# One-pass graph attention: the 0/1 matrices move from GpSimd to VectorE, and more messages to ScalarE

### What does this kernel compute?

```python
def _L0_gnn_ref(x, edge_attr, W_src, W_dst, att_src, att_dst, bias, ...):
    N, E, IN_DIM, HEADS, OUT_DIM, N_GRAPHS = (3125, 50000, 256, 4, 64, 8)
    HC = HEADS * OUT_DIM
    src, dst = (edge_index[0], edge_index[1])
    n = x.shape[0]
    h_src = (x @ W_src).reshape(n, HEADS, OUT_DIM)
    h_dst = (x @ W_dst).reshape(n, HEADS, OUT_DIM)
    a_src = jnp.einsum('nhc,hc->nh', h_src, att_src)
    a_dst = jnp.einsum('nhc,hc->nh', h_dst, att_dst)
    e = a_src[src] + a_dst[dst]
    e = jnp.where(e > 0, e, NEG_SLOPE * e)
    m = jax.ops.segment_max(e, dst, num_segments=n)
    p = jnp.exp(e - m[dst])
    denom = jax.ops.segment_sum(p, dst, num_segments=n)
    alpha = p / jnp.maximum(denom[dst], 1e-16)
    msg = alpha[:, :, None] * h_src[src]
    out = jax.ops.segment_sum(msg, dst, num_segments=n).reshape(n, HC) + bias
    ...
```

### Which lines change?

VectorE makes all eight 0/1 matrices of a group in one comparison (`shape`), straight from the sorted records, and `local` and its copy are gone; GpSimd has only the gathers. `PARTS` has one part, so VectorE makes the messages of tiles 0 and 1, and ScalarE those of tiles 2 to 7. ScalarE's step has a new order: the transposed matrices are taken before the source terms are collected, the transposed source terms (`sources`) are copied ahead of the exponential, and the exponential of the correction comes between the messages of the first two tiles and of the last four. `top` has the head outside the tile, so that the masking product reads it in order. TensorE transposes the source terms one tile earlier in its step.

```diff
--- before.py
+++ after.py
@@ -876,7 +876,6 @@
         TA = U * TH
         Q = 2 * TH
         tbi, tbx = ph.sb("tbi", [P, ET], I32), ph.sb("tbx", [P, ET + 1])
-        local = ph.sb("local", [P, NS, U])
         idx = ph.sb("idx", [P, NS, U], I32)
         S, Sb = ph.sb("S", [P, NS, U, P]), ph.sb("Sb", [P, 2, U, P], BF16)
         ST = ph.sb("ST", [P, U, P], BF16)
@@ -884,7 +883,7 @@
         picks, pick = ph.sb("picks", [TA, U, HEADS]), ph.sb("pick", [TA, U, HEADS, P], BF16)
         GA, AT = ph.sb("GA", [P, U, TH], BF16), ph.sb("AT", [TA, 2, P], BF16)
         Q3, rest = ph.sb("Q3", [P, NB, TERMS, HEADS], BF16), ph.sb("rest", [P, NB, HEADS])
-        top = ph.sb("top", [P, 2, U + 1, HEADS])
+        top = ph.sb("top", [P, 2, HEADS, U + 1])
         same, mine = ph.sb("same", [P, U, U + 1]), ph.sb("mine", [P, 2, U, HEADS, U + 1])
         fin, F3, left = ph.sb("fin", [P, 2, U, HEADS]), ph.sb("F3", [P, U, TERMS, HEADS], BF16), ph.sb("left", [P, U, HEADS])
         pair, pair2, gap = ph.sb("pair", [P, 2, HEADS]), ph.sb("pair2", [P, 2, HEADS]), ph.sb("gap", [P, HEADS])
@@ -901,11 +900,11 @@
         big = bigi[:].bitcast(F32)
         GROUPS = ET // U
         QUADS = GROUPS // NS
-        PARTS = ((0, 2), (2, 4))
+        PARTS = ((0, 2),)
         NPART = len(PARTS)
         got, before = ph.gathers(k, QUADS)
         ready, primed, listed, mapped = ph.sem("ready"), ph.sem("primed"), ph.sem("listed"), ph.sem("mapped")
-        indexed, turns, built, halved = ph.sem("indexed"), ph.sem("turns"), ph.sem("built"), ph.sem("halved")
+        indexed, turns, built, halved, shaped = (ph.sem(n) for n in ("indexed", "turns", "built", "halved", "shaped"))
         collected, aturned, acopied, spread, topped = ph.sem("collected"), ph.sem("aturned"), ph.sem("acopied"), ph.sem("spread"), ph.sem("topped")
         maxed, paired, corrected, scaled = ph.sem("maxed"), ph.sem("paired"), ph.sem("corrected"), ph.sem("scaled")
         trans, tcopied, asked = ph.sem("trans"), ph.sem("tcopied"), ph.sem("asked")
@@ -933,11 +932,10 @@
             @block.scalar
             def _(act):
                 def index(n, r):
-                    nc.scalar.copy(local[:, r], SRT[:, bass.ds(n * U, U), 1])
                     nc.scalar.copy(idx[:, r], SRT[:, bass.ds(n * U, U), 0]).then_inc(indexed, 1)
 
                 def halve(n, r):
-                    act.wait_ge(built, n + 1)
+                    act.wait_ge(shaped, n + 1)
                     nc.scalar.copy(Sb[:, r % 2], S[:, r]).then_inc(halved, 1)
 
                 def collect(n, r, i):
@@ -961,9 +959,9 @@
                     act.wait_ge(paired, n + 1)
                     nc.scalar.activation(corr[:], gap[:], ACT.Exp).then_inc(corrected, 1)
 
-                def messages(n, r):
+                def messages(n, r, a, z):
                     act.wait_ge(weighed, n + 1)
-                    for u in range(LATE, U):
+                    for u in range(a, z):
                         for h in range(HEADS):
                             last = nc.scalar.activation(M[:, r % 2, u, h, 0:HD], G[:, r, u, h * HD:(h + 1) * HD], ACT.Copy,
                                                         scale=M[:, r % 2, u, h, HD:HW])
@@ -975,19 +973,18 @@
                         act.wait_ge(msgs, NPART * (n + 1))
                     if there(0) and there(4):
                         index(n + 4, r)
-                    if there(0):
-                        correct(n)
-                    if there(3):
-                        collect(n + 3, (r + 3) % NS, i + 1 if r else i)
                     if there(2):
                         take_turned(n + 2)
                     if there(3):
+                        collect(n + 3, (r + 3) % NS, i + 1 if r else i)
+                    if there(3):
                         halve(n + 3, (r + 3) % NS)
+                        sources(n + 3, (r + 3) % NS)
                     if there(1):
                         weigh(n + 1, r + 1)
-                        messages(n + 1, (r + 1) % NS)
-                    if there(3):
-                        sources(n + 3, (r + 3) % NS)
+                        messages(n + 1, (r + 1) % NS, LATE, LATE + 2)
+                        correct(n + 1)
+                        messages(n + 1, (r + 1) % NS, LATE + 2, U)
 
                 for n in range(NS):
                     index(n, n)
@@ -995,12 +992,6 @@
 
             @block.gpsimd
             def _(pool):
-                def build(n, r):
-                    pool.sem_inc(turns)
-                    for u in range(U):
-                        last = nc.gpsimd.tensor_scalar(S[:, r, u], k.cols[:], local[:, r, u:u + 1], None, ALU.is_equal)
-                    last.then_inc(built, 1)
-
                 def fetch(n, r):
                     pool.sem_inc(turns)
                     for u in range(U):
@@ -1010,17 +1001,12 @@
 
                 for n in range(NS):
                     pool.wait_ge(indexed, n + 1)
-                    if n < 3:
-                        build(n, n)
                     fetch(n, n)
                 with pool.Fori(1, QUADS) as i:
                     for r in range(NS):
                         n = NS * i + r
                         pool.wait_ge(indexed, n + 1)
-                        build(n - 1, (r - 1) % NS)
                         fetch(n, r)
-                pool.wait_ge(msgs, NPART * (GROUPS - NS + 1))
-                build(GROUPS - 1, NS - 1)
 
             @block.tensor
             def _(pe):
@@ -1085,7 +1071,7 @@
                             ask(n + 1, blocks)
                         if u == 2 and there(2):
                             turn(n + 2, (r + 2) % NS)
-                        if u == 5 and there(3):
+                        if u == 4 and there(3):
                             turn_sources(n + 3)
                         if there(0) and u >= 1:
                             product(n, r, u - 1)
@@ -1115,9 +1101,14 @@
                 ch.wait()
                 dve.sem_inc(ready, 1)
 
+                def shape(n, r):
+                    nc.vector.tensor_tensor(
+                        S[:, r, 0:U], k.cols[:].unsqueeze(1).broadcast_to([P, U, P]),
+                        SRT[:, bass.ds(n * U + 0, U), 1].unsqueeze(2).broadcast_to([P, U, P]), ALU.is_equal).then_inc(shaped, 1)
+
                 def largest(n, r, u):
                     dve.wait_ge(spread, n * U + u + 1)
-                    nc.vector.tensor_reduce(top[:, r % 2, u + 1], psM[u % NM][:, 0:HEADS * P].rearrange("p (h e) -> p h e", h=HEADS),
+                    nc.vector.tensor_reduce(top[:, r % 2, :, u + 1], psM[u % NM][:, 0:HEADS * P].rearrange("p (h e) -> p h e", h=HEADS),
                                             AXX, ALU.max).then_inc(topped, 1)
 
                 def maxima(n, r):
@@ -1134,7 +1125,7 @@
                         dve.wait_ge(topped, U * n + U + NM)
                         ch.wait()
                         ch.mark(nc.vector.tensor_tensor(mine[:, hf], same[:].unsqueeze(2).broadcast_to([P, U, HEADS, U + 1]),
-                                                        top[:, hf].rearrange("p v h -> p h v").unsqueeze(1).broadcast_to([P, U, HEADS, U + 1]),
+                                                        top[:, hf].unsqueeze(1).broadcast_to([P, U, HEADS, U + 1]),
                                                         ALU.mult))
                     def most():
                         ch.wait()
@@ -1144,7 +1135,7 @@
                         ch.mark(nc.vector.tensor_scalar(F3[:, :, 0], fin[:, hf], big[:, 0:1], None, ALU.subtract))
                     def low():
                         ch.wait()
-                        ch.mark(nc.vector.tensor_copy(top[:, 1 - hf, 0], fin[:, hf, U - 1]))
+                        ch.mark(nc.vector.tensor_copy(top[:, 1 - hf, :, 0], fin[:, hf, U - 1]))
                         ch.mark(nc.vector.scalar_tensor_tensor(left[:], fin[:, hf], big[:, 0:1], F3[:, :, 0], ALU.subtract, ALU.subtract))
                     def middle():
                         ch.wait()
@@ -1236,20 +1227,18 @@
                         dve.wait_ge(weighed, n + 1)
                         message(r, 0)
                     gap_leaky()
-                    for j in range(1, NPART):
-                        if there(0):
-                            message(r, j)
-                        if j == 1:
-                            apart()
                     reduce[0]()
+                    apart()
                     reduce[1]()
+                    if there(3):
+                        shape(n + 3, (r + 3) % NS)
+                    whole()
+                    reduce[2]()
                     if there(0):
                         scale(n, b[0])
                     into[0]()
-                    whole()
-                    reduce[2]()
+                    plus()
                     into[1]()
-                    plus()
                     reduce[3]()
                     into[2]()
                     leaky()
```

### What did one profiled run look like?

The page is one execution under the profiler, slowest core; times in us unless marked ns, Lnnn a source line. Parts: engine busy times, 40 slices in busy tenths (PEclk is TensorE's granted clock), DMA queues, the critical chain, the costliest instruction groups (busy, mean ns, idle before and its releaser), DMA issues. The chain is left out here.

```text
span 19437.8 us, 683245 instructions
## 1 busy us (share of the span) xinstructions
PE 12980.8 (67%) x250869; PEld 10028.4 (52%) x250870; DVE 11674.9 (60%) x68713; ACT 5995.8 (31%) x41949; POOL 5640.9 (29%) x6174
## 2 busy tenths in 40 slices
PE   2323777525885564554568888888888888888887
PEld 1212444313553342342347777777777767777776
DVE  3324777721124443444467777777777777777777
ACT  0000444200110010010025555555455545554555
POOL 3452777645556646646620000000000000000000
PEclk9755777657997676676655555555555555555555
DMA  0000222211113333333310000000000000000000
GB/s 19 6 18 18 61 62 63 49 33 34 26 46 92 89 80 89 88 79 89 89 37 4 4 4 4 4 4 4 4 4 4 4 4 4 4 4 4 4 4 17
DMA packets 352414, 609.47 MB, mean 31 GB/s; under 512 B 157501, under 2 KB 232222, under 8 KB 348988
## 3 DMA queue, kind: packets, MB, share of 16 engines
q0 software_dynamic: 223104, 471.33, 9.1%
q1 hardware_dynamic: 126524, 100.27, 1.7%
HBM read 508.72 MB, written 62.45 MB: 29 GB/s over the span
## 5 line engine op out<-in xcount | busy, mean ns | idle before, releaser
L2402 PE MATMUL lr_ZI<-ls_h,ls_V 128*128 128x1 f16 x150000 | 5019.7, 166 | 1682.0 <-DVE ls_h L2451 1417.2
L2402 PEld LDWEIGHTS lr_ZI<-ls_h,ls_V 128*128 128x128 f16 x150000 | 4500.9, 105 | 2689.0 <-DVE ls_h L2451 2649.9
L2419 ACT ACTIVATE ls_tg<-lr_ZI 128x2 f32<-128x2 f32 x12500 | 2154.5, 172 | 4641.1 <-PE lr_ZI L2402 4553.9
L671 PE MATMUL prop_sum<-prop_G,prop_S 128*128 128x256 f32 x4992 | 1875.4, 521 | 1874.4 <-issue 1154.7
L2446 DVE TENSOR_TENSOR_SCAN lr_c<-ls_tg,ls_one_hc 128x2 f32<-128x2 f32 x12500 | 2127.9, 171 | 1448.0 <-ACT ls_tg L2419 1339.4
L2402 PE MATMUL lr_ZO<-ls_h,ls_V 128*128 128x1 f16 x75000 | 2864.6, 165 | 0.0
L657 POOL DMA_INDIRECT prop_G<-hop_table,prop_idx x2496 | 2372.1, 950 | 1610.1 <-issue 721.1
L2358 POOL COPY ls_HT<-ls_h 128x250 f32 x50 | 19.9, 397 | 9381.4 <-DVE ls_h L2456 9381.4
L2402 PEld LDWEIGHTS lr_ZO<-ls_h,ls_V 128*128 128x128 f16 x75000 | 2483.4, 104 | 0.0
L671 PEld LDWEIGHTS prop_sum<-prop_G,prop_S 128*128 128x128 f32 x4992 | 1133.0, 254 | 2616.8 <-issue 2430.4
L2451 DVE TENSOR_TENSOR ls_h<-ls_to 128x1 f16<-128x1 f32 x12500 | 2036.3, 163 | 474.2 <-ACT ls_to L2424 15.8
(11 more groups left out here) (455 smaller groups left out, 14290.7 us busy)
## 6 DMA issues: line engine op xcount, KB each, us to landing
prop_G<-hop_table,prop_idx POOLq DMA_INDIRECT x2496
mow_W<-in_L_ffn_W SPq DMA_DIRECT2D x16, 1024.0 KB
moe_out<-me_Ys SPq DMA_DIRECT2D x108, 128.0 KB
all_X<-gat_table,gs_idx POOLq DMA_INDIRECT x832
hop_table<-ht_T SPq DMA_DIRECT2D x50, 256.0 KB, 2.1
sd_records<-sc_rec,sc_place POOLq DMA_INDIRECT x784
ss_records<-me_recs,me_places POOLq DMA_INDIRECT x540
gat_table<-gt_hs SPq DMA_DIRECT2D x50, 128.0 KB
```

The source lines that it names most:

```text
L671: nc.tensor.matmul(ps[u][:, 0:D], S[:, r % 2, u, :], G[:, r, u, :], start=True, stop=True).then_inc(mm, 1)
L2402: mm = nc.tensor.matmul(place(hf, bank, col, 1), (V2 if part == "21" else V1)[:, q, ROWS.index(row), :], hx[:, prev, q, 1:2], start=False, ...
L2419: nc.scalar.activation(tg[:, s % 2, m, :], place(hf, m, col, 2), ACT.Tanh, scale=back).then_inc(gates[m], 1)
```

### What were the times without the change?

| what | value |
|---|---|
| median time | 19433.31 us |
| profiled execution, its own time | 19439.51 us |
| profiled execution, span | 19437.8 us |
| TensorE (PE) busy | 12980.8 us, 67% |
| VectorE (DVE) busy | 11674.9 us, 60% |
| ScalarE (ACT) busy | 5995.8 us, 31% |
| GpSimd (POOL) busy | 5640.9 us, 29% |
| window 1880 to 3760 us (attention): PE / DVE / ACT / POOL busy | 1293.69 / 1354.35 / 737.83 / 1323.93 us |

### Faster or slower?

New time over old: 1.0079, so slower.

| | before | after |
|---|---|---|
| median time, 8 runs each, same chips | 19440.6 us | 19601.36 us |
| ratio after to before (95% interval) | | 1.0079 (1.0068 to 1.009) |
| span of the profiled execution | 19437.8 us | 19565.7 us |
| attention, first to last addition into `acc` | 1950.4 to 3752.6 us | 1944.7 to 3937.9 us |
| period of a group (see below), mean | 17.60 us | 19.55 us |

The kernel became slower by 161 us, where a gain of about 210 us had been forecast. The additions into `acc` span 191 us more (1993.2 against 1802.2 us); the stages that the diff does not touch were 63 us shorter in the profiled pair (57 us behind the attention, 19565.7 - 3937.9 against 19437.8 - 3752.6, and 6 us ahead of it), which is why the two spans differ by 128 us only.

What follows compares the result with a forecast made beforehand. A GpSimd ring was taken to bound the 17.6 us group; without its matrices VectorE would, at 13.3 + 0.7 + 1.6 = 15.6 us. Saving 2.0 us a group, 208 us over 104, gave 19220 us, range 19100 to 19350 us.

Steps and rivals of the forecast that it cites:

- A ring of row numbers, matrices, gathers and copy sets the pace, and 4.8 us leave it: Attention, GpSimd and ScalarE's copy: 4.8 us matrices, 10.2 us gathers and 2.6 us waiting make the period; the change removes 4.8.
- VectorE's own work grows by 0.3 us: VectorE's group step: gains a 1.2 us comparison, loses a 0.69 us message instruction; masking product falls from 677 ns to 0.45 us.
- ScalarE has room for 2 us more: ScalarE's group step: eight added multiplications of 245 ns, 2 us on 7.1 us, were said to fit.
- VectorE sets the pace with 0.7 us of waiting for block numbers and 1.6 us of waits on TensorE: Attention after the change: 13.3 us of VectorE work plus these two waits gives 15.6 us a group, 2.0 us less.
- The way to the other side: ScalarE's wait for VectorE's correction between messages might close an 18.2 us ring, giving 19495 us; over 0.2% slower had chance 0.04.

### Why was the prediction wrong?

**The main cause.** While gathers that GpSimd issued are in flight, VectorE gets the results of TensorE up to several microseconds late. VectorE takes eight maxima a group, each of a spread (TensorE's products that set a tile's source terms out over the destinations), and with the change the last spread of nearly every group lies behind the onset of that delay. Without gathers a group took 14.78 us in the changed kernel and 14.93 us in the kernel before it; with them 19.55 and 17.60 us. So the gathers cost 4.8 us a group in the changed kernel and 2.7 us in the one before, and all of the loss of 1.95 us a group, 200 us over 104 groups, appears only with them; the measured loss of the kernel is 161 us, with the untouched stages 63 us shorter in the profiled pair. Replacing the gathers by as many plain transfers of the same size from SyncE gave 14.79 us, and cutting them to 64 bytes a row gave nothing (with such rows in both kernels, on a slower chip, 20.73 us a group after the change against 18.91 us before it): it is the gathers as GpSimd issues them, and neither the bytes nor DMA traffic as such.

**Two rivals that the traces answer.** The first: taking the gathers out, or leaving them to SyncE, also shortens the path from row numbers to source terms, so a ring of waits through the gathers would open too. But in the changed kernel ScalarE waited 14.2 us in all of the 104 groups for gathered rows, and in the group looked at closely TensorE had started the last spread at 2810.58 us while its signal came at 2817.50 us: the delay lies behind the start of that work, when its wait for other engines had ended. Over 2000 to 3400 us, 440 of the 1423 signals of TensorE that the changed kernel's trace holds came over 0.1 us after the modelled end of their product, and 331 over 1 us; without gathers it was 1 of 1947, and with SyncE's transfers 2 of 1951. Of the signals of VectorE and ScalarE that the trace of the changed kernel holds, none came over 0.1 us after the end of its instruction (0 of 2225 and 0 of 909). The second: TensorE's granted clock was 0.74 with gathers and 0.85 without. But the late maxima of the changed kernel stood at the 2.4 GHz level, 3.71 us after the modelled end in the mean, and without gathers the wait was 0.04 us at either level.

**Why it costs 1.95 us more than before.** The two traces suggest it by correlation; no run moved the gathers by that one microsecond alone, so this part is argued and not shown. In both kernels the effect sets in 2 to 3 us after a group's first gather. Over the groups of the kernel before, the idle time ahead of the last maximum depends on when the last spread ends:

| end of the last spread, us after the group's first gather | groups | mean idle ahead of the last maximum |
|---|---|---|
| before the change, 1 to 2 | 18 | 0.00 us |
| before the change, 2 to 2.5 | 27 | 0.40 us |
| before the change, 2.5 to 3 | 23 | 1.20 us |
| before the change, 3 to 3.5 | 17 | 1.74 us |
| before the change, over 3.5 | 10 | 2.00 us |
| after the change, 3.5 to 4 | 87 | 2.81 us |
| after the change, over 4 | 8 | 2.65 us |

In the kernel before, the median end of the last spread is 2.57 us after the group's first gather, and about half of the groups slipped through nearly free. After, it is 3.58 us, and no group does. The phase does not account for all of it: where the last spread ended over 3.5 us after the first gather, the kernel before idled 2.00 us and the kernel after 2.8 us. The last spread itself ends at nearly the same point of the step (10.37 us, from 10.20). It is the first gather that is early: at 6.80 us of the step in nearly every group, where before it came at 7.27 us as the median and up to 9.2 us, with GpSimd's 4.8 us of matrices in front of it. By this reading that work had been a delay that did good; without it, and with row numbers freed only behind ScalarE's last four message tiles, all gathers fell one microsecond too early for the last spread.

**Step by step:**

- *A ring of row numbers, matrices, gathers and copy sets the pace, and 4.8 us leave it.* This is the step that failed. The sum 4.8 + 10.2 + 2.6 us did match the period, but GpSimd's wait for row numbers was slack that ended when VectorE got there. With the 4.8 us gone, that sum should have fallen; instead GpSimd's wait for row numbers grew from 271 to 977.7 us, and the period with it. With eight useless comparisons put back on GpSimd ahead of the gathers the changed kernel took 1.0036 of the kernel before on the same chip, where the change alone had 1.0079 on another: no sign that the work costs time. So the 4.8 us were not on the path; what held the step up in their place was VectorE's wait for TensorE's late results.
- *VectorE's own work grows by 0.3 us.* Right: the comparison was estimated at 1.2 us and took 1.216, the masking product at 0.45 and took 0.458. The durations of a step add up to 15.32 us after and 15.08 us before (they overlap in part).
- *ScalarE has room for 2 us more.* Right: it took 1.7 us more a group (913.49 against 737.83 us over 104) and still idled 886 us ahead of the correction, 8.5 us a group.
- *VectorE sets the pace with 0.7 us of waiting for block numbers and 1.6 us of waits on TensorE.* The 0.7 us were right (73.1 us over 104 groups). The 1.6 us are the term of the sum that failed: the idle in a step was 5.63 us, 4.0 us more, which is the distance from the forecast 15.6 us a group to the measured 19.55 us. It had been 4.03 us in the profile before, which showed it as time ahead of maxima and additions; it was taken for a consequence of GpSimd's ring that would go with it. The 1.20 us of idle with no gathers shows that 1.6 us would have been a fair number for everything else.
- *The way to the other side: ScalarE's wait for the correction closes a ring of 18.2 us.* It got the side right by luck, as its mechanism is not what the traces show: with the correction moved back to the start of ScalarE's step, which cut that wait from 886.0 to 26.6 us, the kernel still took 1.0045 of the kernel before on its chip, and a group 19.68 us where the kernel before needs about 18.7 us by estimate. Against the 1.0079 of the change that is about half of the loss back at most, from different chips.

**What stays open.** Whether the matrix products themselves run late or only their signals arrive late. The semaphore events of the trace point to the signals: of 1328 pairs of neighbouring signals of a spread and of a message product in the changed kernel 88 came less than 0.12 us apart, down to 0.04 us, while without gathers none of 1420 came closer than 0.44 us. Two results 0.04 us apart are hard to explain by the work. The traces with gathers hold 1550 of the 1664 such signals, so the counts are rough. Which part of a gather by GpSimd does it (its descriptors, its row numbers, its scattered rows, its completions, or its 9.7 us of issuing against SyncE's 3.7) was not tried. Nor was the changed kernel run on the slower chip, which leaves open how much of the loss ScalarE's new order carries.

The Trainium skill, SBUF — State Buffer, section "SBUF: two separate sides", says that engine accesses and DMA accesses of that memory don't contend. By that rule fewer bytes should not help, and this case's runs agree: at 3 GB/s instead of 55 the changed kernel took 1.0105 of the kernel before on its chip, against 1.0079. It also says that GpSimd and VectorE can lock each other out where VectorE reads two operands from that memory and GpSimd reads it too. No such lock is seen here: the masking product, which reads two, took 458 ns in the changed kernel, both in the 64 groups with a gather's issue under it and in the 35 without one.

The Trainium skill, DMA: Bandwidth & Descriptors, section "SWDGE vs HWDGE vs iDMA", says that a DMA from GpSimd goes through descriptors that software writes into SBUF, and one from SyncE does not touch that path. This case's pair bears on it, but does not single out the descriptors: 19.55 us a group by the first path, 14.79 us by the second.

### What carries over to other kernels?

Before counting on time that is taken off an engine, put the idle time of the others against the phase of the gathers: the idle that followed them here was neither that engine's work nor a ring, and it stayed when the work went. Where a long pipeline needs gathers from GpSimd, their place in the step can count more than GpSimd's load: here one microsecond of shift between the gathers and a group's last spread went with a loss of 1.95 us, where the added vector work was 0.24 us. A sum of busy and waiting times that matches a period does not show that this engine sets it, since busy time and idle time add up to the period for every engine; a run with that engine's work taken away or added again shows it.

### What did the runs show of the hardware?

Gathers by GpSimd delay what VectorE gets from TensorE, from 2 to 4 us after the first of eight gathers until 11 or 12 us after it, for 64-byte rows as much as for 1064-byte rows: 4.8 us a group in one kernel and 2.7 us in another. Plain transfers from SyncE at 74 GB/s beside the same work cost nothing that can be seen (14.79 against 14.78 us). The signals of VectorE and ScalarE show no such delay (0 of 2225 and 0 of 909 by over 0.1 us, against 440 of 1423 of TensorE's). A modelled end of a matrix product in the profile can therefore lie far ahead of the moment when its consumer may start: 2811.2 against 2817.5 us in the group shown.
